# A gated-memory and mixture-of-experts block: experts and combine share one block, fewer turns in the expert loop, route and first tiles reordered

## What was changed

Five things are changed together. (1) Experts and combine get one instruction block and one set of semaphores, so no barrier stands between them; the output tile `eo` and the table `goes` are allocated outside, and combine waits itself for what it needs: the sync queue for all result scatters, TensorE for the weights of the shared expert and, before its first down product, for the last copy of an expert result. (2) `turn_h` makes three turns a step instead of four: the rest of 64 inner values of both tiles lies side by side in `hh` and is turned once. The product of the odd tile is written in two instructions, the copy of the even tile is half as long. (3) The rows of tiles 2 to 7 are loaded by the sync queue, ahead of the weights of experts 4 to 7, and ScalarE's first copies come in another order. TensorE starts tile 0 before it turns tiles 2 to 5. (4) The waits for the scatters of the fast weights move from the end of that phase to the end of route. (5) In route the masks are made by VectorE instead of GpSimd, and the sums over earlier token groups (`upto_c`, `all_c`, `ahead`) are made before the tile tables instead of behind them.

```diff
+    def adopt(self, open_ones):
+        self.taken.extend(open_ones)
...
-        rows_out = [sems.take(f"f_rows_out{i}") for i in range(RR // 2)]
+        rows_out = [nc.alloc_semaphore(f"f_rows_out{i}") for i in range(RR // 2)]
...
-            for i in range(RR // 2):
-                pool.wait_ge(rows_out[i], 16 * TOPK * len([j for j in range(TT - LATE) if j % RR // 2 == i]))
+    return rows_out
...
@@ -1401,13 +1404,14 @@
-def phase_route(nc, T, ident, z, mask, run, ones, low, valid, slot, beyond, need, first_row, freed, wexp, rows, dest):
+def phase_route(nc, T, ident, z, mask, run, ones, low, valid, slot, beyond, need, first_row, freed, wexp, rows, dest, rows_out):
+        sems.adopt(rows_out)
...
+            step(v.tensor_tensor(upto[0:E, 0:E], low[0:E, 0:E], ident[0:E, 0:E], ALU.add))
+            step(v.tensor_copy(upto[0:E, E:2 * E], ident[0:E, 0:E]))
...
+            step(v.memset(same[:, :], 0.0))
+            step(v.memset(cross[:, :], 0.0))
+            step(v.tensor_copy(early[:, :], low[:, :]))
+            settle()
+            for h in range(2):
+                half = slice(h * CH, (h + 1) * CH)
+                step(v.memset(same[half, half], 1.0))
+            step(v.memset(cross[0:CH, CH:P], 1.0))
+            step(v.memset(early[0:CH, CH:P], 0.0))
...
+            for c in range(1, NC - 1):
+                for g in range(NG):
+                    step(v.tensor_tensor(earlier[:, g, :, c + 1, :], earlier[:, g, :, c, :], tiles[:, g, :, c, :], ALU.add))
+                settle()
+            for g in range(NG):
+                step(v.tensor_tensor(all_c[:, 2 * g:2 * g + 2, :], earlier[:, g, :, NC - 1, :], tiles[:, g, :, NC - 1, :], ALU.add))
+                step(v.tensor_copy(ahead[:, 2 * g, :], run[:, g * 2 * NC, :]))
             settle()
-            step(v.tensor_scalar(minus[:, :], lane[:, 0:1], -1.0, None, ALU.mult))
+            for g in range(NG):
+                step(v.tensor_tensor(ahead[:, 2 * g + 1, :], run[:, g * 2 * NC, :], all_c[:, 2 * g, :], ALU.add), "ahead")
...
-            for c in range(1, NC - 1):
-                for g in range(NG):
-                    step(v.tensor_tensor(earlier[:, g, :, c + 1, :], earlier[:, g, :, c, :], tiles[:, g, :, c, :], ALU.add))
-                settle()
-            for g in range(NG):
-                step(v.tensor_tensor(all_c[:, 2 * g:2 * g + 2, :], earlier[:, g, :, NC - 1, :], tiles[:, g, :, NC - 1, :], ALU.add))
-                step(v.tensor_copy(ahead[:, 2 * g, :], run[:, g * 2 * NC, :]))
-            settle()
-            for g in range(NG):
-                step(v.tensor_tensor(ahead[:, 2 * g + 1, :], run[:, g * 2 * NC, :], all_c[:, 2 * g, :], ALU.add), "ahead")
...
-            pe.wait_ge(s_pool, 5)
...
-            pe.wait_ge(s_half, 5)
             pe.wait_ge(s_v, marks["ahead"])
             for g in range(NG):
+                if g == 2:
+                    pe.wait_ge(s_v, marks["need"])
...
-            pool.memset(upto[:, 0:E], 1.0).then_inc(s_pool, 1)
-            pool.memset(upto[:, E:2 * E], 0.0).then_inc(s_pool, 1)
-            pool.wait_ge(s_pool, 3)
-            pool.affine_select(out=upto[:, 0:E], in_=upto[:, 0:E], compare_op=ALU.is_gt, fill=0.0, base=1,
-                               pattern=[[1, E]], channel_multiplier=-1).then_inc(s_pool, 1)
-            pool.affine_select(out=upto[:, E:2 * E], in_=upto[:, E:2 * E], compare_op=ALU.not_equal, fill=1.0, base=0,
-                               pattern=[[-1, E]], channel_multiplier=1).then_inc(s_pool, 1)
...
-            pool.memset(same[:, :], 0.0).then_inc(s_pool, 1)
-            pool.memset(cross[:, :], 0.0).then_inc(s_pool, 1)
-            pool.wait_ge(s_pool, 9)
-            for h in range(2):
-                half = slice(h * CH, (h + 1) * CH)
-                if h:
-                    pool.wait_ge(s_half, h)
-                pool.memset(same[half, half], 1.0).then_inc(s_half, 1)
-            pool.wait_ge(s_half, 2)
-            pool.memset(cross[0:CH, CH:P], 1.0).then_inc(s_half, 1)
-            pool.wait_ge(s_half, 3)
-            pool.tensor_copy(early[:, :], low[:, :]).then_inc(s_half, 1)
-            pool.wait_ge(s_half, 4)
-            pool.memset(early[0:CH, CH:P], 0.0).then_inc(s_half, 1)
...
+            for i in range(ROWS_KEPT // 2):
+                pool.wait_ge(rows_out[i], 16 * TOPK * len([j for j in range(TT - LATE) if j % ROWS_KEPT // 2 == i]))
...
-        hh = sb("hh", [P, 2, FM + P])
+        hh = sb("hh", [P, 2 * F + P - FM])
...
-        block = ctx.enter_context(nc.Block(no_gpsimd_drain=True))
...
+            for m in range(2, GB, 2):
+                for i, starts in numbers(mybir.EngineType.SP, first_row, 0, E * STRETCH, m).items():
+                    for h, at in enumerate(starts):
+                        sp.dma_start(xg[i][h * RT:(h + 1) * RT, :], T["buf"][bass.ds(at, RT), :]).then_inc(gi[i], 16)
...
-            sp.wait_ge(next_in, 16 * (4 + XR))
...
-                lo = FM if n % 2 == 0 else F - P
-                pe.transpose(psH[:, n % 2, 0:P], hh[:, n % 2, 0:P], ident[:, :])
-                pe.transpose(psH[:, n % 2, P:2 * P], hh[:, n % 2, lo:lo + P], ident[:, :]).then_inc(hp, 1)
+                if n % 2 == 0:
+                    pe.transpose(psH[:, 0, 0:P], hh[:, 0:P], ident[:, :]).then_inc(hp, 1)
+                else:
+                    pe.transpose(psH[:, 1, 0:P], hh[:, 2 * F - FM:2 * F + P - FM], ident[:, :])
+                    pe.transpose(psH[:, 1, P:2 * P], hh[:, FM:2 * F - FM], ident[:, :]).then_inc(hp, 1)
...
-                pe.matmul(psD[0:RT, n % 2, 0:D], hT[rows, n % 2, 1, 0:RT], rest[rows, :], start=False, stop=True)
-                pe.matmul(psD[RT:P, n % 2, 0:D], hT[rows, n % 2, 1, RT:P], down2[rows, n % 2, D:2 * D], start=False, stop=True).then_inc(dp, 1)
+                pe.matmul(psD[0:RT, n % 2, 0:D], hT[rows, 1, 1, 0:RT], rest[rows, :], start=False, stop=True)
+                pe.matmul(psD[RT:P, n % 2, 0:D], hT[rows, 1, 1, RT:P], down2[rows, n % 2, D:2 * D], start=False, stop=True).then_inc(dp, 1)
...
-            for n in range(-4, NT + 2, 2):
+            each(turn_x, 0)
+            find(0)
+            gate_up(0)
+            each(turn_x, 2)
+            find(2)
+            gate_up(1)
+            each(turn_x, 4)
+            find(4)
+            each(turn_h, 0)
+            for n in range(2, NT + 2, 2):
...
             keep_up(0)
+            keep_x(0)
+            keep_x(1)
             keep_up(1)
-            find_rows(2)
-            for m in range(2, 4):
-                for h in range(2):
-                    load_x(m, h)
-            for n in range(-4, NT + 2, 2):
+            keep_x(2)
+            keep_x(3)
+            for n in range(0, NT + 2, 2):
...
-            for b in range(OB):
-                act.wait_ge(out[b], 16 * (NT // OB))
...
-                v.tensor_copy(hT[:, n % 2, :, :].rearrange("p k t -> p (k t)"), psH[:, n % 2, 0:2 * P]).then_inc(htd, 1)
+                if n % 2 == 0:
+                    v.tensor_copy(hT[:, 0, 0, :], psH[:, 0, 0:P]).then_inc(htd, 1)
+                else:
+                    v.tensor_copy(hT[:, 1, :, :].rearrange("p k t -> p (k t)"), psH[:, 1, 0:2 * P]).then_inc(htd, 1)
...
-                v.wait_ge(hp, thru(n - 2))
-                v.tensor_tensor(hh[:, n % 2, 0:F], psGU[:, n % 2, F:2 * F], sgm[:, n % 2, :], ALU.mult).then_inc(hd, 1)
+                v.wait_ge(hp, thru(n - 1 - n % 2))
+                if n % 2 == 0:
+                    v.tensor_tensor(hh[:, 0:F], psGU[:, 0, F:2 * F], sgm[:, 0, :], ALU.mult).then_inc(hd, 1)
+                else:
+                    v.tensor_tensor(hh[:, F:2 * F - FM], psGU[:, 1, F + FM:2 * F], sgm[:, 1, FM:F], ALU.mult)
+                    v.tensor_tensor(hh[:, 2 * F - FM:2 * F], psGU[:, 1, F:F + FM], sgm[:, 1, 0:FM], ALU.mult).then_inc(hd, 1)
...
+    return {"out": out, "eod": (eod, thru(NT - 1)), "next_in": (next_in, 16 * (4 + XR))}
...
+            for s in placed["out"]:
+                sp.wait_ge(s, 16 * (NT // OB))
...
+                if t == 0:
+                    pe.wait_ge(*placed["eod"])
...
+            pe.wait_ge(*placed["next_in"])
...
+            sems = stack.enter_context(PhaseSems(nc))
+            block = stack.enter_context(nc.Block(no_gpsimd_drain=True))
+            placed = phase_experts(nc, T, sems, block, ident, slot, beyond, need, first_row, freed, z, mask, valid, key, keys, wk, wexp, wsh, wdn,
+                                   xh, eo, goes)
+        phase_combine(nc, T, sems, block, ident, wk, wsh, wdn, xh, placed)
```

More of the change, by code:

```diff
@@ L33 @@
 WRING = 8
+OB = 4
 UP = 2 * F * KD
@@ L1449, in phase_route @@
             "pool", "count", "end", "row", "left", "v", "exp", "rank", "w", "sent"))
-        s_half = sems.take("t_half")
         block = ctx.enter_context(nc.Block(no_gpsimd_drain=True))
@@ L1483, in _ @@
                 step(v.tensor_copy(earlier[:, g, :, 1, :], tiles[:, g, :, 0, :]))
-            v.wait_ge(s_pool, 8)
+            v.wait_ge(s_pool, 3)
```

(53 more changed lines are left out.)

## What the kernel has to compute

```python
scores = jax.nn.softmax(x @ gate_w.T, axis=-1)
topk_w, topk_idx = jax.lax.top_k(scores, TOP_K)                 # 6 of 64
topk_w = topk_w / (topk_w.sum(-1, keepdims=True) + 1e-20)
...
buf = jnp.zeros((E, C, D), x.dtype).at[se, pos_c].add(jnp.where(valid[:, None], x[st], 0))
g = jnp.einsum('ecd,efd->ecf', buf, w_gate)                     # inner size F = 176
u = jnp.einsum('ecd,efd->ecf', buf, w_up)
eo = jnp.einsum('ecf,edf->ecd', jax.nn.silu(g) * u, w_down)
gathered = eo[se, pos_c] * (sw * valid.astype(sw.dtype))[:, None]
y = jnp.zeros_like(x).at[st].add(gathered).reshape(B, S, D)
return y + _shared_swiglu(hidden_states, sh_gate, sh_up, sh_down)   # inner size 352
```

## Where the time went without the edit

| | |
|---|---|
| time, median of 3 runs | 1659.45 us (1658.81 to 1660.39) |
| time of the profiled execution | 1659.82 us |
| its span | 1658.0 us, 44404 instructions |
| busy: TensorE, VectorE, ScalarE, GpSimd | 90%, 77%, 61%, 47% |
| DMA | 264.40 MB, mean 159 GB/s |
| route | 911.6 to 932.5 us |
| experts | 932.5 to 1513.0 us |
| combine | 1515.2 to 1658.0 us |

### Its profile

The page is one execution under the profiler, slowest core; times in us unless marked ns, Lnnn a source line. Parts: engine busy times, 40 slices in busy tenths (PEclk is TensorE's granted clock), DMA queues, the critical chain, the costliest instruction groups (busy, mean ns, idle before and its releaser), DMA issues. The chain is left out here.

```text
span 1658.0 us, 44404 instructions
## 1 busy us (share of the span) xinstructions
PE 1496.2 (90%) x12590; PEld 1005.8 (61%) x12655; DVE 1272.3 (77%) x4402; ACT 1003.2 (61%) x2284; POOL 786.5 (47%) x848
## 2 busy tenths in 40 slices
PE   7995889999999999999974499999999999997997
PEld 4664667677777777777763255555555555554775
DVE  4663777888888888889884587777777777773887
ACT  4773676767667776676661266666666666662221
POOL 1333233666666666666677334433433443442333
PEclk9996899999999999999995699999999999998999
DMA  3874454554555542223223666666666667524996
GB/s 115 258 236 154 128 156 124 158 160 150 156 160 160 159 148 89 88 82 94 92 69 108 175 183 203 195 194 199 201 192 195 205 191 204 183 79 97 251 246 144
DMA packets 264982, 264.40 MB, mean 159 GB/s; under 512 B 87467, under 2 KB 236313, under 8 KB 264752
## 3 DMA queue, kind: packets, MB, share of 16 engines
q1 hardware_dynamic: 203504, 175.70, 36.8%
q0 software_dynamic: 19968, 51.16, 8.5%
q10 hardware_dynamic: 41280, 34.77, 8.3%
HBM read 142.70 MB, written 122.98 MB: 160 GB/s over the span
## 5 line engine op out<-in xcount | busy, mean ns | idle before, releaser
L1745 POOL DMA_INDIRECT scratch_y<-e_eo,e_goes x224 | 222.6, 994 | 357.8 <-ACT e_eo L1828 314.4
L1770 PE MATMUL e_psGU<-wexp,e_xT 128*64 x896 | 290.1, 467 | 0.0
L1772 PE MATMUL e_psGU<-e_up,e_xT 128*64 128x352 f32 x896 | 290.0, 467 | 0.0
L1374 POOL TENSOR_TENSOR f_wnr<-f_wss,f_half 128x4 f32<-128x4 f32 x96 | 112.2, 1169 | 197.0 <-DVE f_wss L1197 196.9
L1364 POOL DMA_INDIRECT scratch_buf<-rows,dest x180 | 183.2, 1018 | 44.9 <-issue 43.5
L1849 ACT ACTIVATE e_up<-wexp 128x704 f32 x224 | 176.9, 790 | 20.6 <-POOLq L1735 20.6
L1770 PEld LDWEIGHTS e_psGU<-wexp,e_xT 128*64 128x64 f32 x896 | 113.8, 137 | 121.8 <-issue 121.8
L1964 DVE COPY e_down<-wexp 128x512 f32 x224 | 94.1, 420 | 101.2 <-PE e_psD L1793 99.2
L1828 ACT ACTIVATE e_eo<-e_psD 128x256 f32<-128x256 f32 x224 | 85.7, 385 | 93.7 <-PE e_psD L1793 47.0
L1817 ACT ACTIVATE e_sgm<-e_psGU 128x176 f32<-128x176 f32 x224 | 71.2, 318 | 93.3 <-PE e_psGU L1772 92.1
L1787 PE MATMUL e_psD<-wexp,e_hT 112*64 x448 | 115.2, 378 | 1.6 <-DVE e_hT L1925 1.6
(11 more groups left out here) (332 smaller groups left out, 4365.2 us busy)
## 6 DMA issues: line engine op xcount, KB each, us to landing
e_xg<-scratch_buf ACTq DMA_DIRECT2D x448, 66.0 KB
scratch_y<-f_blank SPq DMA_DIRECT2D x64, 384.0 KB
c_g<-scratch_y SPq DMA_DIRECT2D x64, 384.0 KB, 5.8
scratch_qkvT<-q_tT SPq DMA_DIRECT2D x16, 768.0 KB
wexp<-in_wgT SPq DMA_DIRECT2D x64, 176.0 KB
wexp<-in_wuT SPq DMA_DIRECT2D x64, 176.0 KB
scratch_buf<-f_blank SPq DMA_DIRECT2D x65, 132.0 KB, 1.9
scratch_kv<-q_y SPq DMA_DIRECT2D x16, 512.0 KB, 2.8
```

Source lines behind the costliest of these rows:

```text
L1374: pool.tensor_tensor(wnr[:, x, cols], wss[:, x, cols], half[:, 0:Q], ALU.pow).then_inc(wn1[x].sem, 1)
L1745: pool.indirect_dma_start(out=T["y"], out_offset=bass.IndirectOffsetOnAxis(goes[:, n:n + 1], 0), in_=eo[:, n % OB, :], in_offset=None, bou ...
L1770: pe.matmul(psGU[0:RT, n % 2, 0:2 * F], xT[:, n % 4, k, 0:RT], ring[:, bass.ds(at[n] + k * 2 * F, 2 * F)], start=(k == 0), stop=(k == KD - 1))
L1772: mm = pe.matmul(psGU[RT:P, n % 2, 0:2 * F], xT[:, n % 4, k, RT:P], up2[:, n % 2, k * 2 * F:(k + 1) * 2 * F], start=(k == 0), stop=(k == K ...
```

## On the chip

Faster: a run takes 1.5% less time than it did.

| | before | after |
|---|---|---|
| time, median | 1659.82 us | 1634.01 us |
| lowest to highest of 4 runs | 1658.81 to 1660.39 | 1633.37 to 1634.68 |
| span of the profiled execution | 1658.0 us | 1633.0 us |

The changed kernel takes 0.985 of the time of before (95% interval 0.9835 to 0.9864), 25.8 us less. (The medians are of the comparison in which both kernels ran; the 1659.45 us above is that of three runs.)

What follows compares the result with a forecast made beforehand. The prediction saw a chain of stages, with TensorE bounding two of the three changed. Gains of 12.0 + 2.6 + 1.4 + 5.5 + 7.0 = 28.5 us gave 1631 us, range 1624 to 1640.

Steps and rivals of the forecast that it cites:

- four of the five terms: Whole kernel: gains of 12.0 us (expert loop), 2.6 and 1.4 (route), 5.5 (first tiles) and 7.0 (combine).
- The turn in the loop: Expert loop: one of four hidden-value turns goes in each of 112 steps, 0.107 us each, about 12.0 us.
- The strongest way to the other side: Expert loop: shared tile makes VectorE's copy last, steps cost 34 us more, end at 1665 us; chance of slower 0.02.
- The first tiles: Start of experts: values wait behind ScalarE's load issues; with those on the sync queue gate_up starts some 5.5 us sooner.
- Route: Route: 2.6 us of POOL's 3.31 us starting wait go; earlier late scatters give 1.4 of 2.4 us.
- the twelve late scatters set its end: End of route: the scatters set the experts' start at 932.48; masks off POOL save some 2.4 us, 1.4 counted.
- Combine: Combine: TensorE's earlier start, slightly earlier loads and a pace slightly under 4.0 us a tile; 7 us counted.
- TensorE would go on at once: Start of combine: without the barrier's 7.82 us wait, TensorE can start at about 1507.5.
- the loads would come 0.5 us sooner: Start of combine: loads of the scattered rows gain only 0.5 us, so the first weighing falls near 1521.
- a faster pace: Combine after the first weighing: transfers or VectorE set the pace at slightly under 4.0 us a tile.

## Afterwards

### Why the prediction held, and where its terms were off

**The result.** The kernel became 25.8 us faster (1659.82 to 1634.01 us); forecast were 28.5 us, 1631 us, with 1624 to 1640 as the range. Direction and range were right; four of the five terms were too large. The largest part, 12 us, comes from one turn (transpose) less in each of the 112 steps of the expert loop, the next from TensorE's head start into combine (5.4 us from the last gate product to the end) and the earlier start of the first tiles (4.6 us).

**The turn in the loop (forecast 12.0 us, measured 12.0 us).** The step said that the turns follow each other every 0.107 us on a TensorE that is never idle, so one less is worth its distance. The step fell from 5.00 to 4.89 us, and from tile 2's first gate product to the last one the loop lost 12.0 us. With the four turns put back, and the products and copies that belong to them, the step was 5.00 us again, the same stretch 551.6 us as before instead of 539.6, and the kernel took 1645.33 us (0.9921 of before against 0.985). The strongest way to the other side, that the shared tile of remaining inner values makes VectorE last in every step, did not come: the step is exactly a turn shorter.

**The first tiles (forecast 5.5 us, measured 4.6 us).** The mechanism was right: ScalarE's seven load issues (5.25 us with the old loads and order put back) held its first copy of x. The first gate product came 5.8 us sooner after the start of the experts. But the forecast stopped at that product. Tile 0 now starts before tiles 2 and 3 are turned, so those turns stand between the gate products of tiles 0 and 1, and from the first product of tile 0 to that of tile 2 the new order takes 6.6 us instead of 5.3. So 1.3 us were given back. The turns were dear there because TensorE's granted clock was still 0.50:

```profile
938.43 1.12 PE L1754 MATMUL e_psX<-ident,e_xg 128*128 128x128 f32 x4
939.47 0.51 PE L1761 MATMUL e_psGU<-wexp,e_xT 128*64 x1
940.81 0.66 PE L1754 MATMUL e_psX<-ident,e_xg 128*128 128x128 f32 x4
```

They took 1.04 us up to the next product; the next four, at full clock, took half of that. With ScalarE's loads and the old order both put back tile 2 came 17.4 us after the start instead of 13.0.

**Route (forecast 2.6 us for the start and 1.4 us for the phase, measured 1.8 and 0.4 us).** For the start the forecast took all but 0.7 us of GpSimd's wait of 3.31 us as the wait for scatters; with the wait moved 1.53 us of it stay. A further 0.9 us of the earlier start was there already ahead of the moved wait, in code that did not change. In the phase one step was wrong: that the twelve late scatters set its end. In the trace of before, VectorE waited 1.23 us at the end, and GpSimd 2.76 us; in the one trace in which the scatters were last, GpSimd waited 2.46 us, so VectorE was last before by 0.3 us. VectorE's chain then got the masks to make as well, 0.8 us of work, and TensorE's last eight groups of products, which VectorE copies at the end, started no earlier than before (13.5 us after the start of route against 13.4). What the traces show behind the 0.4 us is that TensorE's granted clock rose in the fifth of these groups instead of at the seventh. It rose by the fifth in all five traces with the whole new route and at the seventh in both with the old one; whether the new order brings that is not shown. GpSimd's earlier scatters bought only 0.1 us between these two traces: with the masks alone back on GpSimd the scatters were last, and route took 20.6 us against 20.4 us, while VectorE waited 3.66 us. The earlier scatters do pay where TensorE's granted clock rises early: route then took 19.2 us, less than the 20.6 us that the scatters allow behind the masks. Two of the five traces with the whole new route are of that kind. The idle time behind each engine at the barrier shows ahead of the change which one sets the end, the one with the shortest. It does not show by how much: GpSimd's 2.76 us hold the landing of its scatters too, so that only 0.3 us of the difference of 1.5 us were to spare.

**Combine (forecast 7 us, measured 5.4 us).** That TensorE would go on at once was right: its first shared product came 5.6 us after the last gate product instead of 13.6, and at full clock. The granted clock was 0.50 from 1515 to 1520 us before, behind 7.8 us of idle time, and 1.00 in the passage after, so the passage also saved the slow products. That the loads would come 0.5 us sooner was wrong: the first load came 13.6 us after the last gate product with the barrier and 13.7 us without; in the other traces without it, between 12.4 and 14.2 us. It follows the last result scatter, by 3.2 us from start to start in both traces. The first weighing then came 6.0 us behind that load instead of 11.5. With TensorE made to wait for the result scatters it was 11.1 us, and from combine's first load to the last tile's first weighing there were 133.5 us, before 134.0, in the change 127.9. The rest of the forecast, another 1.2 us by a faster pace, hardly came (0.5 us, lost again behind the last tile): the tile fell only from 4.00 to 3.98 us. VectorE now worked without a pause, and its second weighing of each tile took 1.04 us instead of 0.48 because GpSimd's addition ran beside it. The forecast had left open whether the transfers or VectorE would set the pace. Without that addition (the output then lacks the residual) the five weighings took 2.57 us instead of 3.12, VectorE caught up with TensorE, and the span from the first weighing to the last tile's fell from 121.9 to 118.0 us. So most of TensorE's lead was not used: VectorE held the pace that TensorE had held before.

**The sum.** Trace by trace: 0.9 us ahead of the change's first act, 1.8 + 0.4 for route, 4.6 for the first tiles, 12.0 for the loop, 5.4 for combine, together 25.1 us, against 25.0 us between the two spans. The terms that the forecast put at 28.5 us came to 24.2 us; the 0.9 us in code that did not change brought the result nearer to it by luck.

### What to carry to other kernels

- An instruction taken out of a loop on an engine that is never idle is worth its distance to the next one, times the steps: 0.107 us times 112 here, to the tenth of a microsecond.
- At a barrier the engine with the shortest idle time sets the end; shortening another engine's work in that stretch gives next to nothing (0.1 us here), and moving work to the last engine costs. The others' margin is not the difference of the idle times where one of them waits for its transfers.
- A head start given to one engine lasts only until the next engine's full rate. Sum that engine's instructions a tile with the neighbours that will now run beside them, not with their durations in gaps.

### What the runs showed of the hardware

VectorE's weighing with both tensors in SBUF (`c_g` and `c_acc`) took 1.04 us instead of 0.48 while GpSimd's addition of two SBUF tiles ran, and its weighing with one tensor in PSUM took 0.47 us beside GpSimd's product. The trace of before shows the same where VectorE runs without a pause, in the last tiles: 3.08 us for five weighings instead of 2.57. Where the addition had begun 0.54 us ahead of the second weighing, as at 1582.69 and 1583.23 us before, the five took 2.57 us. The Trainium skill, "SBUF — State Buffer", section "Who interferes with whom", states that a VectorE instruction with two SBUF inputs contends with a GpSimd instruction that reads SBUF, and that one with at most one, outside the 2-port perf modes, does not. The traces agree on both.

The places of route on the time axis varied from run to run with the same code ahead of it: it began between 906.2 and 909.0 us in the traces with the moved wait. A term of one or two microseconds is read from a stretch inside a trace, not from the span. Route itself was 20.4 us long in three traces in which TensorE's granted clock rose in the middle of its last eight groups of products (0.80 us apart, then 0.41 us), and 19.2 us in two in which it rose during the first of them.
